# Gate weights of a mixture of experts: spread over the partitions by DMA instead of by matmul

**Profiler page.** One profiled execution on the slowest core, in us unless ns is written; L12 is line 12 of the kernel. 1 busy time (PEld: TensorE's weight loads), 2 busy tenths in 40 slices (PEclk: granted clock), 3 DMA queues, 4 the chain that ended last, 5 costly groups with the idle time before them and its releaser, 6 DMA issues.

```text
span 306.4 us, 6117 instructions
## 1 busy us (share of the span) xinstructions
PE 270.1 (88%) x2509; PEld 125.7 (41%) x2509; DVE 190.1 (62%) x361; ACT 190.4 (62%) x222; POOL 125.1 (41%) x89
## 2 busy tenths in 40 slices
PE   0899999998775898998968999599999999999994
PEld 0654525255552564664745322133233333224343
DVE  3273687957987777669789529327781476184144
ACT  1123717389577869689795675356677657764730
POOL 1004320968996884957504023511343313340330
PEclk9999999999999999999999999689999999999997
DMA  7999992000000100000000000000100010001001
GB/s 165 276 338 338 243 148 52 4 19 20 0 2 1 36 2 2 2 3 0 4 0 2 1 2 0 2 0 0 37 0 0 2 34 0 2 1 36 0 2 34
DMA packets 18263, 13.90 MB, mean 45 GB/s; under 512 B 7836, under 2 KB 17438, under 8 KB 18236
## 3 DMA queue, kind: packets, MB, share of 16 engines
q1 hardware_dynamic: 13588, 9.06, 12.6%
q10 hardware_dynamic: 4648, 4.46, 5.3%
HBM read 11.68 MB, written 1.05 MB: 42 GB/s over the span
## 4 chain that ended last, share of the span: by engine, by line
PE 57%; DVE 15%; ACT 9%; POOL 6%; issue 5%; DMA 5%; SPq 2%; DVEq 0%; ACTq 0%; POOLq 0%
PE ps L1820 17%; PE ps L1800 8%; DMA xs<-x_dram 5%; PE ps L1585 5%; PE ps L1802 4%; PE ps L1389 4%; POOL xs L1327 3%; PE ps L1604 3%; ACT xs L633 3%; PE ps L1830 2%; ACT xs L648 2%; PE ps L1556 2%; DVE xs L1170 2%; DVE mpart L949 1%; DVE xs L1056 1%
## 5 line engine op out<-in xcount | busy, mean ns | idle before, releaser
L1327 POOL TENSOR_TENSOR xs<-xs 128x1024 f16<-128x1024 f32 x24 | 52.8, 2213 | 19.4 <-ACT xs L648 19.2
L1359 POOL TENSOR_TENSOR xs<-xs 128x1024 f32<-128x1024 f32 x11 | 26.4, 2401 | 56.7 <-DVE xs L1170 56.7
L710 ACT ACTIVATE xs<-ps,b_sb 128x1024 f32<-128x1024 f32 x32 | 33.9, 1110 | 18.8 <-PE ps L1803 18.8
L1170 DVE TENSOR_TENSOR xs<-ps,xs 128x512 f32<-128x512 f32 x30 | 19.3, 684 | 40.9 <-PE ps L1820 27.4
L633 ACT ACTIVATE xs<-ps 128x1024 f16<-128x1024 f32 x32 | 33.3, 1041 | 8.5 <-PE ps L1585 8.4
L1820 PE MATMUL ps<-xs,w_sb 128*64 128x512 f32 x128 | 32.6, 632 | 4.1 <-DVE xs L1170 4.1
L949 DVE TENSOR_REDUCE mpart<-ps 128x1 f32<-128x512 f32 x48 | 31.3, 689 | 6.8 <-PE ps L1556 6.8
L1800 PE MATMUL ps<-FA,WA 128*128 128x512 f16 x128 | 34.0, 387 | 1.2 <-DVE parts L1010 0.7
L1389 PE MATMUL ps<-xs,G 128*64 128x512 f32 (+1 forms) x160 | 32.9, 542 | 1.6 <-DMA xs<-x_dram 1.6
L648 ACT ACTIVATE xs<-ps 128x1024 f32<-128x1024 f32 x32 | 33.3, 1041 | 1.3 <-POOL xs L1327 0.8
L710 ACT ACTIVATE QB<-ps,b_sb 128x1024 f32<-128x1024 f32 x16 | 16.9, 1110 | 14.2 <-PE ps L1803 14.2
(11 more groups left out here) (234 smaller groups left out, 543.3 us busy)
## 6 DMA issues: line engine op xcount, KB each, us to landing
xs<-x_dram ACTq DMA_DIRECT2D x3, 1024.0 KB, 16.6
xs<-x_dram SPq DMA_DIRECT2D x3, 1024.0 KB, 19.1
w1f<-w_dram SPq DMA_DIRECT2D x2, 512.0 KB, 16.5
out_dram<-h_tok SPq DMA_DIRECT2D x3, 256.0 KB
wf_sb<-wf_dram SPq DMA_DIRECT2D x1, 630.0 KB
xs<-x_dram SPq DMA_DIRECT2D x1, 576.0 KB, 9.1
xs<-x_dram ACTq DMA_DIRECT2D x1, 576.0 KB, 11.2
KA<-ktab_dram SPq DMA_DIRECT2D x4, 128.0 KB, 12.4
```

The costliest lines, as they stand in the source:

```text
L710: nc.scalar.activation(hid(x), banks(2 * (x % 2), 2), ACT.Gelu, bias=b1_sb[:, n:n + 1], scale=1.0 / WSCALE).then_inc(gelu_done, 1)
L1327: nc.gpsimd.tensor_tensor(Plo[:, t % PART_RING, :], P32[:, t % P_RING, :], Phi[:, t % PART_RING, :], ALU.subtract).then_inc(plo_done, 1)
L1359: nc.gpsimd.tensor_tensor(esum, esum, eterm, ALU.add).then_inc(sum_ready, 1)
```

**Starting point.**

| what | before |
|---|---|
| median time | 308.43 us |
| the profiled execution's own time | 308.17 us |
| its span in the trace | 306.4 us |
| TensorE busy | 270.1 us (88%) |
| VectorE busy | 190.1 us (62%) |
| ScalarE busy | 190.4 us (62%) |
| GpSimd busy | 125.1 us (41%) |
| TensorE busy from 225 to 240 us | 15.00 of 15.00 us |

**Task.**

```python
gate_logits = xf @ Wg + bg
top_w, top_i = jax.lax.top_k(gate_logits, 2)
top_w = jax.nn.softmax(top_w, axis=-1)
w_dense = jnp.sum(jax.nn.one_hot(top_i, E) * top_w[..., None], axis=1)
for e in range(E):                       # E = 8, hidden size 256
    h = gelu(xf @ W1[e] + b1[e])
    out = out + w_dense[:, e:e + 1] * (h @ W2[e] + b2[e])
```

**Change tried.** The transposed weights get a second form: eight float32 rows `wrow`, one per expert, with the high and low parts of the weights summed by two accumulating matmuls. ScalarE copies them to partitions 64 to 71, and eight transfers per batch, issued by SyncE's queue, copy each row 64 times into the partitions of its expert. The four pairs of a batch have a buffer each (`wide`, in the place of the attention's queries and keys) where there were two. The selection matrix, its matmuls and ScalarE's copies go, as does the clearing of the lower half of `wT` on GpSimd. The class scores, the class exponentials, squares, norms and gates stand at other places in the programs of the engines.

```diff
+        wide = [t[:, 0:4 * SEQ].bitcast(F32).rearrange("p (r n) -> p r n", r=2) for t in (KA, KB)]
-        wT = w1f[:, :].bitcast(F16)
+        wT = w1f[0:64, :].bitcast(F16)
+        wrow = w1f[64:64 + E, 0:2 * SEQ].rearrange("p (r n) -> p r n", r=2)
...
+        def wspread(p):
+            return wide[p // 2][:, p % 2, :]
...  SyncE
+            def spread_weights(b):
+                sp.wait_ge(rows_copied, b + 1)
+                for p in range(PAIRS):
+                    if b:
+                        sp.wait_ge(term_ready, 2 * ((b - 1) * PAIRS + p + 1))
+                    for o in range(2):
+                        e = 2 * p + o
+                        sp.dma_start(wspread(p)[64 * o:64 * o + 64, :], wrow[e:e + 1, b % 2, :].unsqueeze(1).broadcast_to([1, 64, SEQ])).then_inc(spread_landed[p], 16)
...
+            spread_weights(0)
+            for b in range(B - 1):
+                spread_weights(b + 1)
+                store(b)
...  ScalarE
             def take_weights(c):
-                act.wait_ge(wT_cleared, 2)
                 act.wait_ge(wT_done, c + 1)
-                nc.scalar.activation(wT[0:64, wT_cols(c)], banks(6, 2)[0:64, 0:wT_count(c)], ACT.Copy).then_inc(wT_copied, 1)
+                if c < B:
+                    if c > 1:
+                        for p in range(PAIRS):
+                            act.wait_ge(spread_landed[p], 32 * (c - 1))
+                    nc.scalar.activation(wrow[:, c % 2, :], banks(6, 2)[64:64 + E, :], ACT.Copy).then_inc(rows_copied, 1)
+                nc.scalar.activation(wT[:, wT_cols(c)], banks(6, 2)[0:64, 0:wT_count(c)], ACT.Copy).then_inc(wT_copied, 1)
-            def copy_spread(b, p):
-                act.wait_ge(spread_done, b * PAIRS + p + 1)
-                if not (b == 0 and p < 2):
-                    act.wait_ge(term_ready, 2 * (b * PAIRS + p - 1))
-                nc.scalar.activation(wspread[:, p % 2, :], banks(6, 2), ACT.Copy).then_inc(spread_copied, 1)
...  VectorE
             def term(b, p):
-                dve.wait_ge(spread_copied, b * PAIRS + p + 1)
+                dve.wait_ge(spread_landed[p], 32 * (b + 1))
...
             def beside(b, u):
                 if b == 0:
                     if u == 0:
+                        second_scale(1)
                         second_centre(2)
                     elif u == 2:
                         norm_variance(N2 + 2, 128, TILES)
                     elif u == 3:
                         norm_again(1)
-                    elif u == 4:
                         second_scale(2)
                     elif u == 5:
                         gate_ranks(1)
+                    elif u == 6:
                         gate_weights(1)
...  TensorE
             def transposed_weights(c):
                 pe.wait_ge(w_ready, 2 * c + 2)
                 for i in range(tile_count(c)):
+                    for g in range(2 if c < B else 0):
+                        nc.tensor.matmul(banks(6, 2)[64:64 + E, 128 * i:128 * i + 128], wcur[:, c * TILES + i, g, 0:E], ident16[:, :],
+                                         start=(g == 0), stop=(g == 1))
                     last = nc.tensor.matmul(banks(6, 2)[0:64, 128 * i:128 * i + 128],
                                             wcur[:, c * TILES + i, :, :].rearrange("p g e -> p (g e)"), ident16[:, :], start=True, stop=True)
...
-            def spread_weights(b, p):
-                for k in range(2):
-                    last = nc.tensor.matmul(ps[:, 6 + k, :], sel_sb[:, p, :], wT[:, cols(b, 512 * k, 512)], start=True, stop=True)
-                last.then_inc(spread_done, 1)
```

More of the change, by code:

```diff
@@ L72, in build @@
         hid_first = later(0, 4 * SEQ).rearrange("p (r n) -> p r n", r=4)
-        wspread = later(4 * SEQ, 2 * SEQ).rearrange("p (r n) -> p r n", r=2)
         own = 6 * SEQ
@@ L144, in build @@
         B2B = sb("B2B", [128, D], F16)
-        sel_sb = sb("sel_sb", [128, E // 2, 128], F16)
         wgf = sb("wgf", [128, E])
@@ L167, in banks @@
             return ps[:, first:first + count, :].rearrange("p b n -> p (b n)")
+        PAIRS = E // 2
         x_landed = [sem(f"x_landed{b}") for b in range(B)]
@@ L268, in build @@
         wcur_cleared = sem("wcur_cleared")
-        wT_cleared = sem("wT_cleared")
         b2_cleared = sem("b2_cleared")
@@ L288, in build @@
         pair_done = sem("pair_done")
-        spread_done = sem("spread_done")
-        spread_copied = sem("spread_copied")
+        rows_copied = sem("rows_copied")
+        spread_landed = [sem(f"spread_landed{p}") for p in range(PAIRS)]
         term_ready = sem("term_ready")
@@ L321, in side @@
             return 2 + (b - 1) * len(ORDER[bank]) + (ORDER[bank].index(what) if b < B else 0)
-        PAIRS = E // 2
         def tile_count(c):
@@ L350, in build @@
         N2 = 1
-        LAST_SIDE = {4: "class scores", 6: "first norms"}
+        CLASS_SCORES_AT, FIRST_NORMS_AT = 4, 6
         LOW_ON_VECTOR = {(0, 7), (1, 7), (2, 7), (3, 3), (3, 4), (3, 5), (3, 6), (3, 7)}
@@ L476, in _ @@
                 sp.dma_start(b2f[32 * g:32 * g + E, :], b2).then_inc(b2_landed, 16)
-            sp.dma_start(sel_sb[:, :, :], sel.rearrange("p (a m) -> p a m", m=128)).then_inc(ffn_w_landed, 16)
             for g in range(2):
@@ L488, in _, with store @@
                 sp.dma_start(KA[0:64, part], KB[64:128, part]).then_inc(hi_moved[b - 1], 16)
-            with sp.Fori(0, B - 1) as b:
-                sp.wait_ge(tokens_done, b + 1)
-                sp.dma_start(out[bass.ds(b, 1), 1:SEQ + 1, :].rearrange("a (i p) d -> p (a i) d", p=128),
-                             h_tok[:, bass.ds(b * TILES, TILES), :]).then_inc(stored, 16)
+            def spread_weights(b):
[6 more added lines that the diff above has]
+                        sp.dma_start(wspread(p)[64 * o:64 * o + 64, :], wrow[e:e + 1, b % 2, :].unsqueeze(1).broadcast_to([1, 64, SEQ])).then_inc(spread_landed[p], 16)
+            def store(b):
+                sp.wait_ge(tokens_done, b + 1)
+                sp.dma_start(out[b, 1:SEQ + 1, :].rearrange("(i p) d -> p i d", p=128),
+                             h_tok[:, b * TILES:(b + 1) * TILES, :]).then_inc(stored, 16)
+            spread_weights(0)
+            for b in range(B - 1):
+                spread_weights(b + 1)
+                store(b)
             for k in range(2):
@@ L593, in split_weights @@
             def split_weights():
-                act.wait_ge(ffn_w_landed, 80)
+                act.wait_ge(ffn_w_landed, 64)
                 nc.scalar.activation(WA[:, :], w1f[:, 0:E * H], ACT.Copy, scale=WSCALE).then_inc(w1_hi, 1)
@@ L641, in exponentials @@
                         square(N2, 128, TILES)
+                    elif b == B - 1 and t == TILES - 2:
+                        class_exponentials()
                     elif b == B - 1 and t == TILES - 1:
@@ L661, in exponentials @@
                         values_hi(B - 1)
[L662 to L665, removed]
             def class_exponentials():
@@ L719, in beside @@
                         take_norm(1)
-                    if u in (2, 4, 6, 7):
-                        copy_spread(0, min(u // 2 - 1, 2) if u < 7 else 3)
                     if u == 2:
@@ L738, in beside @@
                     take_weights(b + 1)
-                if u % 2 == 1:
-                    copy_spread(b, u // 2)
             gelu(0, 0)
             gelu(0, 1)
+            square(N2 + 1, 128, TILES)
             for b in range(B):
@@ L1102, in _ @@
             norm_variance(N2, 128, TILES)
-            low_parts(B - 1, 3, 4)
+            low_parts(B - 1, 3, 5)
             second_scale(0)
-            low_parts(B - 1, 4, 5)
-            second_centre(1)
-            low_parts(B - 1, 5, 6)
+            low_parts(B - 1, 5, 7)
+            norm_again(0)
+            low_parts(B - 1, 7, TILES)
             dve.wait_ge(cq_exp, 3)
             nc.vector.tensor_tensor(diagonal(Pzl), Pz32[:, :].rearrange("p (b t) -> p b t", b=B), diagonal(Pzh), ALU.subtract).then_inc(cq_split, 1)
-            low_parts(B - 1, 6, 7)
-            norm_again(0)
-            low_parts(B - 1, 7, TILES)
+            second_centre(1)
             gate_ranks(0)
-            norm_variance(N2 + 1, 128, TILES)
             normalise(B - 1)
@@ L1123, in _ @@
             gate_weights(0)
-            second_scale(1)
+            norm_variance(N2 + 1, 128, TILES)
             def split_sum(b):
@@ L1169, in term @@
                     part = slice(512 * k, 512 * k + 512)
-                    nc.vector.tensor_tensor((eterm if p else esum)[:, part], ps[:, 4 + k, :], wspread[:, p % 2, part], ALU.mult).then_inc(term_ready, 1)
+                    nc.vector.tensor_tensor((eterm if p else esum)[:, part], ps[:, 4 + k, :], wspread(p)[:, part], ALU.mult).then_inc(term_ready, 1)
             def beside(b, u):
@@ L1225, in _ @@
             p = PAIRS - 1
-            dve.wait_ge(spread_copied, B * PAIRS)
+            dve.wait_ge(spread_landed[p], 32 * B)
             dve.wait_ge(pair_done, B * PAIRS)
@@ L1230, in _ @@
```

(69 more changed lines are left out.)

**Forecast.** TensorE was taken to bound the expert stage; net 3.9 us from matmuls and 5.3 us from the wait made 9.2 us, less about 0.5 us for batch 0, giving 299.5 us, range 293 to 320.

**Outcome.** Change in run time: +54.4%.

The changed kernel takes 475.63 us (474.28 to 477.46, four runs) against 308.23 us for the kernel before, measured beside it: a ratio of 1.544, 95% interval 1.537 to 1.551. The forecast was 299.5 us, range 293 to 320.

The account below looks back on a forecast made before the run.

Parts of the forecast that it names:

- the forecast's own price of 4.7 us: Expert stage, TensorE: 64 added matmuls of 128 columns cost 4.7 us, by the rate of seven transposes in 0.51 us.
- the 8.6 us of the spreading matmuls: Expert stage: 16 pairs of spreading matmuls leave TensorE, at 0.54 us each, 8.6 us saved.
- the wait that the forecast counted on: TensorE's 3.60 us wait before 195.73 for VectorE's product goes, with at least 1.7 us of slower matmuls: 5.3 us.
- hidden beside TensorE: Eight 256 KB transfers per batch run beside TensorE while one takes less than about 3.8 us.
- the bad case: Spreading transfers: reading one partition limits, 4.4 us or more each; stage at the queue's pace, near 311 us; chance 30%.
- The price of the slow case: Expert stage at the queue's pace: near 311 us at 4.4 us a transfer, each further microsecond adding 32 us.
- an estimate, beside its sum: Spreading transfers: if the skill's 27.6 GB/s for one port's partitions holds for reads, 9.5 us each, kernel near 480 us.
- The gain on TensorE: Expert stage: 8.6 us off for spreading matmuls, 4.7 us on for 64 added matmuls, net 3.9 us.
- plus 0.5: Batch 0: about 0.5 us given back, as the first rows leave only some 5 us before their product is needed.
- The lower clock that it was to take along: After the 3.60 us wait, eight matmuls took 3.68 us against 1.94; at least these 1.7 us were to go.

**Why it would not have been 299.5 us either.**

With transfers that read 64 partitions the kernel took 312.1 us. Two stretches of its TensorE timeline are longer than before: the transposes of the weights, where three matmuls now stand for one, and the matmuls that close a batch, where weights of 64 rows follow weights of 128. One of eight tiles of each, in the run that reads 64 partitions (the rows and columns of the weights stand before the shape of the data that streams through them):

```profile
166.55 0.28 PE L1709 MATMUL ps<-ident,xs 128*8 128x128 f16 x2
166.75 0.24 PE L1711 MATMUL ps<-ident,xs 128*64 128x128 f16 x1
166.93 0.27 PE L1709 MATMUL ps<-ident,xs 128*8 128x128 f16 x2
...
243.51 0.23 PE L1823 MATMUL ps<-fold,xs 128*128 128x64 f16 x2
243.68 0.20 PE L1826 MATMUL ps<-B2A,w1f 64*128 64x64 f16 x1
243.72 0.19 PE L1827 MATMUL ps<-B2B,w1f 64*128 64x64 f16 x1
243.84 0.23 PE L1823 MATMUL ps<-fold,xs 128*128 128x64 f16 x2
```

A tile of the transposes takes 0.38 us from start to start (166.93 less 166.55) and all eight 3.0 us; eight transposes alone took about 0.5 us before. Within a tile the two matmuls of 8 columns still overlap (0.28 us for both); the steps from 8 to 64 columns and back take 0.20 and 0.18 us each. A tile of the closing matmuls takes 0.33 us (243.84 less 243.51), and all eight 2.62 us; before they took 0.94 us. Three runs, on top of the one that reads 64 partitions, undo the cut of the rows, the summing matmuls, and both. They were measured in another session (308.55 us for the kernel before beside the run with 64 partitions, 309.27 beside these three), so that a difference between the two sessions is good to about 1 us:

```diff
 # transposed weights of 128 rows again
-wT = w1f[0:64, :].bitcast(F16)
+wT = w1f[:, :].bitcast(F16)          # rows 64 to 127 cleared by GpSimd; wrow in a tile of its own
...
-nc.tensor.matmul(to, wT[:, cols(b, 128 * i, 128)], B2A[0:64, :], start=False, stop=False)
+nc.tensor.matmul(to, wT[:, cols(b, 128 * i, 128)], B2A[:, :], start=False, stop=False)
...
 # no summed rows
-for g in range(2 if c < B else 0):
-    nc.tensor.matmul(banks(6, 2)[64:64 + E, 128 * i:128 * i + 128], wcur[:, c * TILES + i, g, 0:E], ident16[:, :],
-                     start=(g == 0), stop=(g == 1))
```

**128 rows.** 

> The run that reads 64 partitions per transfer (312.1 us; values not the right ones), with one more part undone: the transposed weights are 128 rows again, the lower 64 cleared by GpSimd, so that the matmuls that add the second biases at the end of a batch have 128 rows like those that fold the sum, as before the change. In the traces this stretch of eight tiles took 0.94 us before and 2.6 us with 64 rows. Theory C (a matmul whose weights have another shape than those of the matmul before it can't overlap with it, and these short ones pay for it four times): 0.94 us again, four times some 1.7 us less, 304 to 307 us. Rival D (the 12 us over the forecast come from waits on VectorE that were moved, or from the transfers beside TensorE): within 1 us of 312.

Measured: 306.2 us (305.06 to 306.36), ratio 0.990 (0.985 to 0.994), within the expectation of theory C. The closing matmuls in its timeline:

```profile
242.41 0.23 PE L1837 MATMUL ps<-fold,xs 128*128 128x64 f16 x2
242.48 0.19 PE L1840 MATMUL ps<-B2A,w1f 128*128 128x64 f16 x1
242.51 0.19 PE L1841 MATMUL ps<-B2B,w1f 128*128 128x64 f16 x1
242.54 0.22 PE L1837 MATMUL ps<-fold,xs 128*128 128x64 f16 x2
```

A tile of the same four matmuls now takes 0.13 us from start to start instead of 0.33. Nothing of them has changed but that two of the four have 128 rows again where they had 64.

**No summed rows.** 

> The run that reads 64 partitions per transfer (312.1 us; values not the right ones), without the 64 matmuls that sum the weights' parts into eight rows, so that the transposing matmuls stand alone again; ScalarE copies eight other rows, so its work is the same. In the traces the eight tiles took 0.5 us before and 3.06 us with the added matmuls. Theory C: four times some 2.5 us less, 301 to 304 us. Theory C', by the forecast's own price of 4.7 us for these matmuls: 307 to 308 us. Rival D: within 1 us of 312.

Measured: 304.11 us (301.68 to 305.15), ratio 0.986 (0.982 to 0.990): 8.0 us less, just over the upper edge of theory C (304), and some 3 us more of a gain than the forecast's price would bring.

**Both.** 

> Both of these edits on the run that reads 64 partitions per transfer (values not the right ones): transposed weights of 128 rows, and no matmuls that sum rows. If the two costs add up and nothing else is amiss: 312.1 less 6.6 less 10 = 295.5 us, 294 to 298, which is 308.5 less the 8.6 us of the spreading matmuls and less most of the wait that the forecast counted on. If VectorE's moved work or the transfers take over as the limit: 299 to 305 us.

Measured: 294.36 us (294.1 to 294.66), ratio 0.953 (0.949 to 0.956). The medians fell by 5.9 and 8.0 us with one edit each, and by 17.7 us with both. In the profiled executions the expert stage, from its first matmul of hidden tiles to its last closing matmul, took 152.9 us with both parts in place, 144.5 with 128 rows, 141.5 without summed rows and 133.1 with both undone. That is 8.4, 11.4 and 19.8 us less: inside the stage the two edits add up. The matmuls themselves explain some 6.7 us of the first (four times 2.62 less 0.94) and 10 us of the second (four times 2.5). The rest goes with the clock. Windows of the run that reads 64 partitions (columns: length, PE busy and count, granted clock, DMA share, GB/s):

```profile
194.00:196.00 2.00, 1.69 (x14) 1.00 0.00 0
196.00:198.00 2.00, 2.00 (x14) 0.79 0.00 0
198.00:200.00 2.00, 2.00 (x8) 0.50 0.19 41
200.00:202.00 2.00, 2.00 (x15) 0.86 0.98 229
...
212.00:214.00 2.00, 2.00 (x7) 0.50 0.55 138
```

and one stretch each of the run that reads 64 partitions, the one with 128 rows, the one without summed rows, and the one with both undone (columns as in the first windows above, the clock third from the end):

```profile
195.00:225.00 30.00, 29.35 (x174) 9.96 (x173) 18.62 (x30) 15.44 (x16) 8.33 (x5) 0.89 0.35 79
195.00:225.00 30.00, 28.52 (x193) 9.93 (x192) 20.79 (x38) 18.26 (x18) 8.28 (x5) 0.94 0.34 79
255.00:285.00 30.00, 29.42 (x209) 10.86 (x208) 11.95 (x28) 15.02 (x16) 5.93 (x4) 0.94 0.26 61
195.00:225.00 30.00, 28.77 (x198) 9.87 (x198) 20.71 (x34) 20.77 (x21) 10.63 (x6) 1.00 0.50 117
```

With both parts in place the clock fell twice from 165 to 285 us: after TensorE had waited 0.87 us for VectorE and then run its 24 short transposing matmuls, and after the closing matmuls of a batch (208.28 to 210.8 us). With 128 rows only the fall at the transposes was left, without summed rows only one after closing matmuls (265.5 to 268.1 us), and with both undone neither, though TensorE waited 0.87 us at the same place there too. A fall costs 1.7 to 1.8 us by these rows (30 us at 0.94), so the clock brings about that much with each edit. These are single executions.

The medians go 3.8 us beyond the sum, the profiled executions only 0.9. Most of the difference is that the profiled execution without summed rows was the fastest of its five: it took 301.68 us at a mean clock of 0.982, the four others 303.61 to 305.15 at 0.969 to 0.975. Where the clock fell in those four isn't recorded.

**Why the prediction was wrong.**

**Main cause.** Each of the 32 transfers that spread a row of gate weights reads one SBUF partition 64 times, and such a source gave 27 GB/s: 9.6 us for 256 KB, where each of the eight transfers of a batch had under 4 us. The expert stage went at the pace of these reads. With the transfers made to read 64 partitions, and bytes, packets, destination and queue left alone, the kernel took 312.1 us instead of 475.6. With four neighbouring partitions as the source the kernel took 523.7 us, with four that stand four apart 315.8 (one execution each): the limit is shared by neighbours, not a limit of the single row, of the number of DMA engines or of the destination.

**The step that failed.** The prediction took it as likeliest that the transfers would be hidden beside TensorE, each in under about 3.8 us (a batch of 31.9 us by eight is 4.0). Its only measured neighbour was a copy of 128 KB out of 64 partitions in 2.2 us, and it took twice that, 4.4 us and 311 us in all, as the price at which the bad case begins. A copy out of 64 partitions says nothing of a copy out of one: it still takes 2.2 us in the changed kernel, in which a transfer out of one row takes 9.6 us. The risk was named and given 30%, too little where no row of the trace spoke for a fast read of one partition.

**The price of the slow case was nearly right.** The prediction said that with 4.4 us a transfer the kernel ends near 311 us, and that each further microsecond adds 32 us. From the first issue at 171.0 us to the last landing at 461.4 us there are 290 us for 32 transfers, 9.1 us each on average. That makes 311 plus 32 times 4.7, or 461 us, and 475.6 was measured. The price left out what comes behind the last landing: the last product and the closing matmuls, which ran at a granted clock of 0.50, took 11 us more to the end of the span at 472.7.

**The rate by the partitions read.** The runs moved 27 GB/s from one row, 25 to 26 from four neighbours, some 100 from four that stand apart. The Trainium skill, SBUF — State Buffer, section on the DMA port swizzle, has 27.6 GB/s for partitions of one port and puts partitions 64 to 67 on one, 64, 68, 72 and 76 on four. By it the prediction reckoned 9.5 us and near 480 us as an estimate, beside its sum. This case agrees, for reads too.

**The gain on TensorE was mis-sized.** The prediction counted 8.6 us off for the spreading matmuls and 4.7 us on for 64 short ones, by the rate of seven transposes in a row. In the trace eight tiles of transposes went from 0.5 to 3.0 us, 10 us over four batches: matmuls of 8 and of 64 weight columns alternate, and where the shape changes they no longer overlap. That it is the change of shape, and not where the 8 columns land, is read from the starts; the runs show only what leaving these matmuls out gives back. A second cost wasn't seen at all: the transposed weights were cut from 128 rows to 64, and the closing matmuls of a batch, which alternate with others of 128 rows, went from 0.94 to 2.6 us. With transfers that read 64 partitions and nothing else changed the kernel took 312.1 us, with the 128 rows back as well 306.2, without the summing matmuls 304.1, and with both 294.4. So with quick transfers the change would still have lost 1.3%, and these two costs were more than its gain. With both costs out it gained 14.9 us (309.3 before, beside that run), close to the 8.6 us for the spreading matmuls and 5.3 us for the wait that the prediction counted. Its sum has a slip besides: 308.4 less 9.2 plus 0.5 is 299.7 us, not 299.5.

The Trainium skill, TensorEngine Tiling (Array Packing), section Tiling Modes, says that a change of tiling mode drains TensorE; the step from 0.13 to 0.33 us per tile when two of its four matmuls go from 128 rows to 64 agrees with it, though no row of a trace names the mode.

**The wait was right.** The prediction expected TensorE's 3.60 us wait for a product that VectorE ran behind the gate of batch 1 to go. In the run that reads 64 partitions the matmuls after a product wait for VectorE once, for 1.0 us, in the whole expert stage (us in total, times, longest):

```profile
PE ps L1810 <- DVE xs L1175: 1.0, 1, 1.0
```

The lower clock that it was to take along came back elsewhere: in that run the granted clock fell to 0.50 twice in this stage, after the transposes and after closing matmuls. With either cost undone one fall was left in the profiled execution, with both undone none.

**What to carry to other kernels.**

A transfer from SBUF is priced by the partitions that it reads as well as by those that it writes: copying one row to many partitions goes at the rate of one small group of partitions, here 27 GB/s, and four sources that stand four partitions apart gave about four times as much. Busy DMA engines with few GB/s beside them are a sign of it (0.97 busy at 29 GB/s here), but not a sure one: with four neighbours as the source a quarter of the engines was busy at the same low rate.

Short matmuls are priced by what stands next to them: in this kernel runs of equal shapes overlapped, and the shapes that alternated here (128 and 64 rows, 8 and 64 columns) did not. A smaller weight tile that looks like less work made the stretch of closing matmuls more than two and a half times as long.

**What was not expected of the hardware.**

- Four neighbouring partitions took 10.5 us a transfer, one partition 9.6 us; a quarter of the engines was busy instead of nearly all. Why they were slower is open.
- Cutting the weights of a short matmul from 128 to 64 rows among others of 128 rows raised a tile of four matmuls from 0.13 to 0.33 us.
- Transfers at 210 GB/s beside TensorE left its granted clock at 1.00 and its long matmuls at 1.94 us for eight, as before the change.
